# A decoder layer on eight cores: products of zeros at the start, a smaller first load, and a last product in float32r

**Profiler page.** How to read it: one execution, slowest core, us unless ns; L and a number is a source line. 1 busy time by engine, 2 the same in 40 slices (tenths; PEclk the granted TensorE clock), 3 DMA queues, 4 the chain that set the end, 5 groups by cost and what they waited for, 6 DMA issues and landing times.

```text
span 162.3 us, 2860 instructions; the slowest of 8 cores (161.5 to 162.8 us)
## 1 busy us (share of the span) xinstructions
PE 150.4 (93%) x1060; PEld 129.0 (79%) x1060; DVE 103.8 (64%) x166; ACT 75.8 (47%) x195; POOL 78.0 (48%) x68
## 2 busy tenths in 40 slices
PE   0289899999999999999999999999999999999893
PEld 0135799989698967697779999989999997877872
DVE  0302729758854561479998356867576598999543
ACT  3101258966937433209101648627191897691010
POOL 4100014060606060097962051978565699799940
PEclk9999999999999999999999999999999999999999
DMA  6899999999999999999999999999999981000001
GB/s 127 232 298 316 335 334 315 336 344 323 335 306 315 314 308 279 186 288 375 291 308 351 338 325 332 326 343 343 272 291 340 323 310 54 4 0 2 0 0 65
DMA packets 12590, 41.72 MB, mean 257 GB/s; under 512 B 1616, under 2 KB 2000, under 8 KB 12368
## 3 DMA queue, kind: packets, MB, share of 16 engines
q1 hardware_dynamic: 12576, 41.54, 81.5%
HBM read 41.28 MB, written 0.26 MB: 256 GB/s over the span
## 4 chain that ended last, share of the span: by engine, by line
PE 68%; DVE 14%; POOL 6%; issue 4%; DMA 4%; ACT 2%; SPq 0%; DVEq 0%; ACTq 0%
PE bank L329 31%; DVE WL L236 6%; PE bank L318 6%; DMA ring<-in_wSQ 4%; POOL WL L236 4%; PE bank L289 4%; PE bank L455 3%; PE bank L481 3%; PE bank L308 3%; PE bank L561 2%; PE bank L301 2%; PE bank L304 2%; PE bank L494 2%; PE bank L497 2%; PE bank L500 2%
## 5 line engine op out<-in xcount | busy, mean ns | idle before, releaser
L236 POOL TENSOR_TENSOR WL<-ring,WH 128x512 fp32r<-128x512 f32 x32 | 48.2, 1529 | 46.0 <-ACT WH L577 46.0
L236 DVE TENSOR_TENSOR WL<-ring,WH 128x512 fp32r<-128x512 f32 x32 | 33.5, 1073 | 1.5 <-ACT WH L577 1.5
L577 ACT ACTIVATE WH<-ring 128x1024 fp32r<-128x1024 f32 x32 | 31.8, 1049 | 0.0
L329 PEld LDWEIGHTS bank<-cT,ring 128*128 128x128 f32 x256 | 29.3, 192 | 1.0 <-issue 0.8
L329 PE MATMUL bank<-cT,ring 128*128 128x128 f32 x256 | 30.1, 276 | 0.0
L329 PE MATMUL bank<-xT,ring 128*128 128x128 f32 x256 | 29.8, 275 | 0.0
L329 PEld LDWEIGHTS bank<-xT,ring 128*128 128x128 f32 x256 | 29.4, 192 | 0.6 <-DVE V L707 0.3
L974 POOL TENSOR_TENSOR cP<-cP,crec 128x512 f32<-128x512 f32 x8 | 8.7, 1087 | 17.0 <-DVE crec L862 16.9
L577 ACT ACTIVATE KT<-bank 128x512 f32<-128x512 f32 x8 | 4.8, 599 | 20.3 <-PE bank L329 20.1
L605 ACT ACTIVATE sP<-sP,smax 128x128 f32<-128x128 f32 x32 | 12.4, 392 | 2.7 <-DVE smax L719 2.6
L652 ACT ACTIVATE cP<-cP,cmax 128x128 f32<-128x128 f32 x32 | 12.5, 392 | 2.6 <-DVE cmax L854 2.6
(11 more groups left out here) (117 smaller groups left out, 223.5 us busy)
## 6 DMA issues: line engine op xcount, KB each, us to landing
ring<-in_wK SPq DMA_DIRECT2D x16, 512.0 KB, 15.1
ring<-in_wV SPq DMA_DIRECT2D x16, 512.0 KB, 14.5
ring<-in_wQ SPq DMA_DIRECT2D x16, 512.0 KB, 17.0
ring<-in_wO SPq DMA_DIRECT2D x16, 512.0 KB, 17.8
pb<-in_posbias SPq DMA_DIRECT2D x8, 256.0 KB, 17.4
ring<-in_wSQ SPq DMA_DIRECT2D x2, 512.0 KB, 7.5
ring<-in_wSO SPq DMA_DIRECT2D x2, 512.0 KB, 16.4
ffn_w<-in_ffn SPq DMA_DIRECT2D x1, 1024.0 KB, 18.8
```

The lines of the kernel that those rows point to most:

```text
L236: e_.tensor_tensor(chunk(WL[j % SETS], e, n), chunk(r, e, n), chunk(WH[j % SETS], e, n).bitcast(F32), ALU.subtract)\
L329: i = mm(chunk(out, h, P), chunk(r, e)[:, h * P:(h + 1) * P], chunk(rhs, e, P), start=(e, h) == (0, 0), stop=(e, h) == (EC - 1, GH - 1))
L577: return nc.scalar.activation(dst, src, ACT.Copy)
```

**Starting point.**

- time, median of 3 runs: 165.43 us (165.31 to 165.7)
- the profiled execution: 164.89 us, span of its slowest core 162.8 us
- PE busy (share of the span): 150.4 us (93%)
- DVE, ACT, POOL busy: 103.8, 75.8, 78.0 us
- memory read: 41.28 MB, 256 GB/s over the span
- chain that ended last: PE 68%, DVE 14%, POOL 6%, issue 4%, DMA 4%, ACT 2%

**Reference program.**

```python
x = x + self_attn(layernorm(x), Wq, Wk, Wv, Wo)          # RoPE, causal softmax
h = layernorm(x)
q = (rmsnorm(h, ln_weight) @ w_q.T).reshape(b, 128, 32, 128)
k, v = ctx @ w_k.T, ctx @ w_v.T                          # w_q, w_k, w_v: 4096 x 512
p = softmax(where(mask, q @ k.T + position_bias, -inf))
x = x + h + (p @ v) @ w_out.T                            # w_out: 512 x 4096
n = layernorm(x)
x = x + n @ weight.T + bias + where(use_lora, (n @ A.T) @ B.T, 0)
```

**Patch.** At the start, TensorE does eight products of a zeroed tile while x is on its way. The identity, the first and the second quarter of SQ are loads of their own, ahead of the rest of the constants. The rows are only centred before the transposes, in two halves, one evacuated by ScalarE and one by VectorE; their factor `rstd` is multiplied into the RoPE tables and into the self-attention's values instead. In self-attention ScalarE does the first exponentials ahead of V 0's high part, and VectorE takes the first transposed probabilities out ahead of V 0's low parts.

At the end, the last product becomes three float32r products from split weights (FH, FL) and split rows (cTH, cTL). ScalarE copies the four high parts of the weights in groups 3 to 5, VectorE subtracts for the low parts, and the summed weights are split too. The third adapter product moves from group 4 into its earlier part, the last from group 5 to group 4. GpSimd's order of its last groups is written out: bias masks 6 and 7 both in group 4, and one low part of O 6 ahead of the last normalisation.

The diff, with the declarations of semaphores left out:

```diff
         xT = sb("xT", [P, D])
-        KT = sb("KT", [P, XH * P])
+        ks = ExitStack()
+        KT = sb("KT", [P, XH * P], scope=ks)
+        ks.close()
+        FL, _rest = sb("FL", [P, WCOLS], F32R), sb("KT_rest", [P, XH * P - WCOLS])
         V = sb("V", [P, XH * P])
...
         madd, valid = sb("madd", [P, P]), sb("valid", [P, 1])
-        lora_in = sb("lora_in", [LROWS, ADAPTERS * SEL + ADAPTERS + 1])
+        ls = ExitStack()
+        lora_in = sb("lora_in", [LROWS, ADAPTERS * SEL + ADAPTERS + 1], scope=ls)
+        ls.close()
+        after_lora = sb("after_lora", [P, 6 * D + 2 * EC], F32R)
+        FH = after_lora[:, 0:4 * D]
+        wsum_hi, wsum_lo = after_lora[:, 4 * D:5 * D], after_lora[:, 5 * D:6 * D]
         rowc = lora_in[:, ADAPTERS * SEL:ADAPTERS * SEL + ADAPTERS + 1]
...
-        ones = madd
+        ones = sb("ones", [P, P], F32R)
...
         def _(sp):
+            first, src = slot(LOADS[0])[0], loads["SQ"]
             sp.dma_start(acc[:], x).then_inc(s_x, 16)
-            sp.dma_start(cst[:], consts).then_inc(s_const, 16)
+            sp.dma_start(ident, consts[:, 0:P]).then_inc(s_ident, 16)
+            sp.dma_start(chunk(first, 0), src[0][:, 0:D]).then_inc(s_first, 16)
+            sp.dma_start(chunk(first, 1), src[0][:, D:2 * D]).then_inc(s_ring[0][0], 16)
+            sp.dma_start(first[:, 2 * D:4 * D], src[1]).then_inc(s_ring[0][1], 16)
+            sp.dma_start(cst[:, P:NCONST], consts[:, P:NCONST]).then_inc(s_const, 16)
             for i, (kind, g) in enumerate(LOADS):
+                if i == 0:
+                    continue
                 if i >= RING:
...
-            pe.wait_ge(s_const, 16)
+            pe.wait_ge(pad_zero, 1)
+            for _ in range(8):
+                mm(bank[2][:, 0:P], kpad[:, 0:P], kpad[:, P:2 * P], start=True, stop=True)
+            pe.wait_ge(s_ident, 16)
+            pe.wait_ge(xc_first, 1)
+            transposes(row, bJ, 2, xt_first)
             pe.wait_ge(xn_done, 1)
-            transposes(row, bJ, EC, x_t)
-            pe.wait_ge(x_out, 1)
-            plain_product(bW[:], ("SQ", 0), xT, p_sq)
+            transposes(row[:, 2 * P:4 * P], bT, 2, x_t)
+            r, s, loaded = slot(("SQ", 0))
+            for e in range(EC):
+                if e == 0:
+                    pe.wait_ge(xo_first, 1)
+                    pe.wait_ge(s_first, 16)
+                elif e < EC - 1:
+                    pe.wait_ge(s[e - 1], loaded)
+                if e == 2:
+                    pe.wait_ge(x_out, 1)
+                i = mm(bW[:], chunk(xT, e, P), chunk(r, e), start=e == 0, stop=e == EC - 1)
+            i.then_inc(p_sq, 1)
             plain_product(bO[:, 0:2 * P], ("SKV", 0), xT, p_skv)
...
                     c_output(g - 2, 0)
+                if g == 4:
+                    lora_product(2)
                 if g:
...
                     c_output(g - 2, 1)
-                    lora_product(g - 2)
+                if 2 <= g <= 4:
+                    lora_product((0, 1, 3)[g - 2])
...
-            def ffn_product(rows):
-                pe.wait_ge(out_evac, rows + 1)
-                for i in range(2):
-                    c = slice(i * D // 2, (i + 1) * D // 2)
-                    for e in range(2 * rows, 2 * rows + 2):
-                        y = mm(bY[i][:, c], chunk(xT, e, P), chunk(ffn_w, e)[:, c], start=e == 0, stop=e == EC - 1)
-                    if rows:
-                        y.then_inc(f_y, 1)
-
-            ffn_product(0)
+            def ffn_product(rows, rows_low, weights_low, i):
+                t, w, c = cTL if rows_low else cTH, FL if weights_low else FH, slice(i * D // 2, (i + 1) * D // 2)
+                for e in range(2 * rows, 2 * rows + 2):
+                    y = mm(bY[i][:, c], chunk(t, e, P), chunk(w, e)[:, c], start=(e, rows_low, weights_low) == (0, 0, 0),
+                           stop=(e, rows_low) == (EC - 1, 1))
+                return y
+            pe.wait_ge(weff_hi, EC)
+            pe.wait_ge(out_hi, 1)
+            for i in range(2):
+                ffn_product(0, 0, 0, i)
+            pe.wait_ge(weff_lo, EC)
+            for i in range(2):
+                ffn_product(0, 0, 1, i)
             pe.wait_ge(xn_done, 4)
             transposes(row[:, 2 * P:4 * P], bank[7], 2, x_t)
+            pe.wait_ge(c_add, GROUPS)
             pe.wait_ge(ones_set, 1)
-            pe.wait_ge(w_sum, EC - 1)
-            pe.wait_ge(c_add, GROUPS)
-            mm(bSUM[:], ones[:], wsum, start=True, stop=True).then_inc(f_sum, 1)
-            ffn_product(1)
+            pe.wait_ge(ws_hi, 1)
+            mm(bSUM[:], ones[:], wsum_hi, start=True, stop=False)
+            pe.wait_ge(ws_lo, 1)
+            mm(bSUM[:], ones[:], wsum_lo, start=False, stop=True).then_inc(f_sum, 1)
+            pe.wait_ge(out_lo, 1)
+            for i in range(2):
+                ffn_product(0, 1, 0, i)
+            pe.wait_ge(out_hi, 2)
+            ffn_product(1, 0, 0, 0)
+            ffn_product(1, 0, 1, 0)
+            ffn_product(1, 0, 0, 1)
+            pe.wait_ge(out_lo, 2)
+            ffn_product(1, 1, 0, 0).then_inc(f_y, 1)
+            ffn_product(1, 0, 1, 1)
+            ffn_product(1, 1, 0, 1).then_inc(f_y, 1)
...
-            act.wait_ge(x_t, 1)
-            copy(xT[:], bJ[:]).then_inc(x_out, 1)
+            act.wait_ge(xt_first, 1)
+            copy(xT[:, 0:2 * P], bJ[:, 0:2 * P]).then_inc(xo_first, 1)
             act.wait_ge(s_ctx, 16)
...
             turned_out("K", 0)
+            s_exps(0)
             high("V", 0)
-            s_exps(0)
             turned_out("K", 1)
...
                 turned_out("Q", g + 2)
+                for e in ((), (), (), (0,), (1,), (2, 3))[g]:
+                    act.wait_ge(weff_done, e + 1)
+                    copy(chunk(FH, e), chunk(ffn_w, e)).then_inc(weff_hi, 1)
                 if g == GROUPS - 3:
...
+            act.wait_ge(w_sum, EC - 1)
+            copy(wsum_hi, wsum).then_inc(ws_hi, 1)
             for i, b in enumerate((bT, bank[7])):
                 act.wait_ge(x_t, 3 + i)
-                copy(xT[:, 2 * i * P:2 * (i + 1) * P], b[:, 0:2 * P]).then_inc(out_evac, 1)
+                copy(cTH[:, 2 * i * P:2 * (i + 1) * P], b[:, 0:2 * P]).then_inc(out_hi, 1)
...
             stats(0, acc)
-            moments(0)
-            normalise(0).then_inc(xn_done, 1)
+            dve.wait_ge(st_done, 1)
+            v.bn_aggr(mv[:, 0:2], st6[:, 0:6]).then_inc(mv_done, 1)
+            dve.wait_ge(mv_done, 1)
+            v.tensor_scalar(row[:, 0:2 * P], acc[:, 0:2 * P], mv[:, 0:1], None, ALU.subtract).then_inc(xc_first, 1)
+            v.tensor_scalar(row[:, 2 * P:4 * P], acc[:, 2 * P:4 * P], mv[:, 0:1], None, ALU.subtract).then_inc(xn_done, 1)
+            v.tensor_scalar(veps[:, 0:1], mv[:, 1:2], EPS, None, ALU.add).then_inc(ve_done, 1)
+            dve.wait_ge(x_t, 1)
+            v.tensor_copy(xT[:, 2 * P:4 * P], bT[:, 0:2 * P]).then_inc(x_out, 1)
+            dve.wait_ge(s_const, 16)
+            dve.wait_ge(rstd_done, 1)
+            tables = cst[:, C_COSQ:C_COSQ + 4 * SD]
+            v.tensor_scalar(tables, tables, rstd[:, 0:1], None, ALU.mult).then_inc(tab_done, 1)
...
             q0, q1 = (t[:].rearrange("p (r k d) -> p r k d", k=SKV, r=GR) for t in qr)
-            dve.wait_ge(s_const, 16)
+            dve.wait_ge(tab_done, 1)
             dve.wait_ge(p_sq, 1)
...
             dve.wait_ge(q_part, 3)
-            dve.wait_ge(pad_zero, 1)
+            dve.wait_ge(pad_zero, 2)
             v.tensor_tensor(blocks(qpad[:], SH)[:, :, 0:SD], blocks(qr[0][:], SH), blocks(qr[1][:], SH), ALU.add)\
...
             dve.wait_ge(k_part, 3)
-            dve.wait_ge(pad_zero, 2)
+            dve.wait_ge(pad_zero, 1)
             v.tensor_tensor(blocks(kpad[:], SKV)[:, :, 0:SD], k0, k1, ALU.add).then_inc(k_rope, 1)
...
             for b in range(BLK):
-                v.tensor_copy(blocks(vpad[:, b * P:(b + 1) * P], TILES)[:, :, b * SD:(b + 1) * SD],
-                              blocks(bO[:, P + b * TILES * SD:P + (b + 1) * TILES * SD], TILES)).then_inc(v_self, 1)
+                v.tensor_scalar(blocks(vpad[:, b * P:(b + 1) * P], TILES)[:, :, b * SD:(b + 1) * SD],
+                                blocks(bO[:, P + b * TILES * SD:P + (b + 1) * TILES * SD], TILES),
+                                rstd[:, 0:1], None, ALU.mult).then_inc(v_self, 1)
             dve.wait_ge(ctx_hi, 1)
...
             s_mask_max(1)
+            s_probs_out(0)
             lows("V", 0)
             s_mask_max(2)
-            s_probs_out(0)
             s_mask_max(3)
...
+            def weff(e):
+                dve.wait_ge(s_ffn, 16)
+                dve.wait_ge(l_mm, e + 1)
+                v.tensor_tensor(chunk(ffn_w, e), bL[:], chunk(ffn_w, e), ALU.add).then_inc(weff_done, 1)
+            def weff_low(e):
+                dve.wait_ge(c_s, GROUPS // 2)
+                dve.wait_ge(weff_hi, e + 1)
```

(85 more changed lines are left out.)

**Outcome.** Change in run time: -0.57%.

The changed kernel takes 164.4 us, the median of 12 runs (163.18 to 165.02), against 165.32 us of the kernel before on the same chip; the ratio is 0.9943 [0.9919, 0.9967], which is 0.6% faster. Forecast was 161.6 us.

A forecast was written before the change was run, and what follows sets the result against it. The prediction took the chain of waits, running through TensorE for two thirds of the span, to bound the kernel. Its sum: 165.43 - 3.2 (start) - 0.7 (float32r) - 0.4 (GpSimd) + 0.5 (splits) = 161.6 us, range 160.2 to 163.6.

The forecast's parts named there:

- The forecast took 3.2 us from it: Start: the first self-attention product was to end 3.2 us earlier, and that gain was to reach the kernel's end.
- products of zeros: Start: they should give back most of the 3.0 us the first self-attention product loses by running at half rate.
- The first product would end at 12.2 us instead of 15.45: Start: the first self-attention product begins near 7 us, its later quarters wait for data, and it ends 3.2 us earlier.
- No later step of the chain waits for a load: After the start: no later load holds up the chain, so the 3.2 us gained should reach the end.
- Four copies and four subtractions: From group 3 on: ScalarE's copies and VectorE's subtractions, with VectorE nine tenths busy, were charged 0.5 us.
- The end would gain 1.1 us: End: 0.7 us from float32r matmuls in the last product, 0.4 from one GpSimd low part fewer ahead of the last group.

**Why the prediction was wrong.**

The direction was right and the size was not: 3.8 us were forecast (165.43 to 161.6), and 0.9 came (165.32 to 164.4). The main cause is at the start. The forecast took 3.2 us from it, most of them from products of zeros that should let the first product (SQ, for self-attention's queries) run at full rate. That product waits for its weights instead: without the zeros the kernel is as fast. The first product of cross-attention's keys (the first K product), the first step behind the start, began 2.13 us earlier on the average core; 0.70 us were given back before self-attention's first values; and the time is that of the slowest core, whose span is only 0.5 us shorter over the executions on record where the average is 1.1 shorter. The stretches below are means of eight cores in one trace each.

- **Products of zeros should give back most of the 3.0 us that the first product loses at half rate.** This step failed. Without the eight zeros the kernel has the same ratio to the one before, 0.9944 against 0.9943, and its first K product starts at 15.79 us on average against 15.91. In the kernel before, the eight matmuls took 5.3 to 6.5 us, mostly at half rate and without a wait between them. Now they begin before the weights have landed, and TensorE waits for these: 1.8 us on average with the zeros, 0.3 without, so the half rate hides in these waits. The zeros are not without effect. On five cores the product ran at full rate and ended at 11.6 us on average, on the other three, whose longest wait for weights was 1.65 to 2.05 us, it ran partly at half rate and ended at 13.9; without zeros it ended at 12.4 on the average of eight. What gave the 2.1 us was the rest of the start: rows centred only, in halves, and in place at 6.2 us on core 4 instead of 8.31, and a first quarter loaded by itself, so that the product began at 6.8 us on average instead of 8.7. The two were not tried apart.
- **The first product would end at 12.2 us instead of 15.45.** The end was forecast well for the average core, 12.5 us; the 15.45 us belong to the slowest core of before, and the average there was 14.65. This makes 0.8 of the missing 1.1 us. On the eight cores the product ended between 10.7 and 15.2. On core 4 its last half of the weights landed at 11.60 us; TensorE had idled 1.44 and 1.74 us, its granted clock was 0.50 (1.2 GHz) from 11.9 to 15.4 us, and the last four matmuls took 3.5 us instead of 2.0. On core 7 it was 0.50 from 8.9 to 12.3 us, after 2.05 us idle. With more zeros in the gaps the last four took at most 1.98 us on every core, so the gaps are what lowered the clock there. All executions on record agree: the mean granted clock of a core's span is under 0.995 in 23 of 96 spans of the changed kernel, in none of 80 without the zeros, in 1 of 56 with more, and in none of 344 of the kernel before. But with more zeros the average core started 0.73 us later, and the kernel was no faster. The forecast took one core for all: in the traces the spread of the first K product's start grew from 1.3 us (17.50 to 18.84) to 4.4 (14.14 to 18.56). The traced execution of the changed kernel is its longest; there the slowest of eight ended at 160.91 us, 0.28 later than before, while the average ended 1.28 earlier.
- **No later step of the chain waits for a load, so the gain should reach the end.** That was true of the old start only. With V 0's split put back ahead of the first exponentials, ScalarE waited up to 2.8 us for V 0's load and the kernel showed no gain clear of noise (ratio 0.9982 [0.9946, 1.0018]). The new order avoids most of this. Still core 0 of the changed kernel waits 0.57 us for a load of K, and takes 26.42 us from the first K product to self-attention's first values; the others take 25.17 to 25.20 where it was 24.64. On those, V 0's low parts take 2.76 us on VectorE instead of 1.50, beside GpSimd's. That this makes the 0.5 us is read from the chain and was not isolated.
- **Four copies and four subtractions would cost 0.5 us in the late groups.** They, the earlier adapters and GpSimd's new order cost 0.91 us in the stretch from group 6's scores to group 7's output product. Most of it is not work but collision: a VectorE subtraction of two SBUF tiles takes 0.69 us if it begins before GpSimd's and 1.7 if it begins after. With the low part of the weights left out alone the stretch took 28.80 us, with GpSimd's old order alone 28.78, with both 28.28, against 28.96 changed and 28.05 before; the last 0.23 us stay open. The Trainium skill says the same in "SBUF — State Buffer", section "SBUF: two separate sides": VectorE with two SBUF inputs and a GpSimd instruction that reads SBUF contend for a shared port pair, the first to start holds it for its whole instruction, and the later one is blocked. The traces agree on who is slowed: VectorE took 0.69 us when first by 0.05 us, and 3.48 us for two parts when second by 0.02.
- **The end would gain 1.1 us (0.7 by the float32r product, 0.4 by GpSimd's order).** From group 7's output product to the last sum it gained 0.77 us (9.23 to 8.46). With GpSimd's old order and all three float32r products kept, this took 9.26 us, as long as in the kernel before: the summed weights came late behind GpSimd's low parts, ScalarE copied the rows behind them, and TensorE waited 0.53 us for these. With the old order and one of the three products left out it took 8.55. So the three products gained only together with the new order.
- With all of the end left as before, the kernel had a ratio of 0.9901 [0.9877, 0.9924]: the whole gain is the start's.

**What to carry to other kernels.**

A gain at the start of a kernel on many cores counts only on the slowest of them, so the spread of the cores' milestones must be read as well as their mean, and a time taken from the slowest core must not be set against one worked out for the average. Warm-up work brought nothing here, because TensorE then waited for data instead; look for such waits first. A step that begins earlier can meet loads that were never late before. Before work is moved onto VectorE or GpSimd, look for pairs of their SBUF subtractions that begin together: their order can turn on hundredths of a microsecond, and undoing one part of a change may only move the collision.

**What the runs showed of the hardware.**

- The granted clock of a core fell to 0.50 after short idle times: 1.44 and 1.74 us with 1.1 us of work between on core 4, 2.05 us on core 7; in both it fell after TensorE had begun again (0.3 and 0.8 us). Core 1 had gaps of 1.2 us twice and kept 1.00.
- The last half of the first product's weights (512 KB, issued at 2.56 us) landed between 8.8 and 11.6 us on the eight cores of the changed kernel's trace.
- The start's matmuls can run at half rate while the granted clock reads 1.00: in the kernel before (6.48 us for eight on its slowest core), without zeros (5.44 us on core 1), and on core 6 of the changed kernel (5.21 us after 1.65 us idle).
- In all traces the stretch from self-attention's first values to group 6's scores took 79.88 to 79.92 us on every core, whatever came before it.
